# Putting the rows of the last mixture of experts at their tokens' places by indirect stores, read back by plain loads

## The edit

Each tile of the last mixture no longer stores its rows as they lie: GpSimd stores them by an indirect transfer (`pool_put`) to the places of their tokens and picks in ys. The first 128 rows of ys take the rows of the padding. The places (`DST`) come from the routing by one more block of columns in the matmul that inverts the positions, and three more VectorE instructions. The groups' rows are then read by one plain load of 256 KB each on SyncE's queue (`sp_got`) into eight buffers that lie in WX, where there were two buffers before, and `pool_post1` with its four gathers a group is gone. All strings of `ORDER` are new, in both phases. Semaphores whose use has ended are taken over for the new transfers. The first mixture's stores and gathers stay as they were. The diff, with the orders and small parts left out:

```diff
@@ -28,6 +28,8 @@
 NX = 4
 EARLY = (2, 3)
 LEFT = 5
+PUT = (2, 3)
+NU = 8
 T0 = tuple(sum(TLS[:k]) for k in range(len(TLS) + 1))
 WE_N = 512 + 4 + 128
@@ -169,83 +171,83 @@
 ORDER = {
     "one": {
         "pe":
...
@@ -571,6 +575,7 @@
         MB = [MoeBufs(Area(nc, b0 + s * bsize, BS - VS - W, s), "e") for s in range(NS)]
         WB = [TileBufs(Area(nc, b0 + s * bsize, BS - VS - W, s), Area(nc, b0 + (s + 1) * bsize - 512 * NX, 128 * NX, s)) for s in range(NS)]
         GZ = [v3(Area(nc, b0 + s * bsize + 4 * (BS - VS - W), W, f"q{s}")("gz", W)[:, :], NT) for s in range(NS)]
+        ROWS = [WX[:, 512 * i:512 * i + 512].rearrange("p (t k d) -> p t k d", t=NT, k=2) for i in range(NU)]
         W2 = {"f": WX, "g": X1f}
         PSt = es.enter_context(nc.psum_tensor("PS", [128, 8, 512], F32))
...
@@ -1747,30 +1754,24 @@
                 for t in range(NT):
                     j = k0 + 2 * t + k
                     gk = GK[h][:, j:j + 1] if y == "g" else PGb[:, 2 * (NT * G + t) + k, 1:2]
-                    i = e.scalar_tensor_tensor(out=acc[:, t, :], in0=GOT[G % 2][:, t, k, :], scalar=gk, in1=acc[:, t, :], op0=ALU.mult, op1=ALU.add)
+                    rows = ROWS[G % NU] if y == "g" else GOT[G % 2]
+                    i = e.scalar_tensor_tensor(out=acc[:, t, :], in0=rows[:, t, k, :], scalar=gk, in1=acc[:, t, :], op0=ALU.mult, op1=ALU.add)
                 i.then_inc(*(sig.inc(G, "q_two", y) if k else o.inc()))
-        def pool_got(e, s, G, y):
-
-            h = half_with(G, y)
-            k0 = 2 * NT * (G - groups_of(h, y)[0])
-            last = 1 if y == "f" else 2 + h
-            if y == "f":
-                e.wait_ge(*bk.now())
-            for q in range(T0[last + 1] - 2 * NS, T0[last + 1]):
+        def pool_got(e, s, G):
+
+            e.wait_ge(*bk.now())
+            for q in range(T0[NH] - 2 * NS, T0[NH]):
                 e.wait_ge(*l_y.landed(q))
             if G >= 2:
-                e.wait_ge(*sig.at(G - 2, "q_two", y))
-            elif y == "g":
-                e.wait_ge(*sig.at(NG - 2 + G, "q_two", "f"))
+                e.wait_ge(*sig.at(G - 2, "q_two", "f"))
             for t in range(NT):
                 for k in range(2):
                     if t or k:
                         yield
-                    j = k0 + 2 * t + k
-                    rows, at = (ys[h], POS[h][:, j:j + 1]) if y == "g" else (yf, POSb[:, 2 * (NT * G + t) + k:2 * (NT * G + t) + k + 1])
-                    e.indirect_dma_start(out=GOT[G % 2][:, t, k, :], out_offset=None, in_=rows,
-                                         in_offset=bass.IndirectOffsetOnAxis(ap=at, axis=0)).then_inc(*l_got.inc(G))
+                    j = 2 * (NT * G + t) + k
+                    e.indirect_dma_start(out=GOT[G % 2][:, t, k, :], out_offset=None, in_=yf,
+                                         in_offset=bass.IndirectOffsetOnAxis(ap=POSb[:, j:j + 1], axis=0)).then_inc(*l_got.inc(G))
         def dve_post0(e, s, G):
             sm, x1 = PO[s], X1[:, NT * G:NT * G + NT, :]
@@ -1851,16 +1852,9 @@
         def dve_post1(e, s, G):
             yield
-            e.wait_ge(*l_got.landed(NG + G))
+            e.wait_ge(*l_rows.landed(G))
             dve_two(e, G, xi(G), "g")
             yield
-
-        def pool_post1(e, s, G):
-            yield
-            yield from pool_got(e, s, G, "g")
-            yield
-
-
         def groups_of(half, y):
             a, b = [HTS[NH * "fg".index(y) + h] // NT for h in range(NH)]
@@ -1885,7 +1879,7 @@
             k = NH * "fg".index(y) + half
             e.wait_ge(*sig.at(k, "r_ids"))
             for j in range(2 * HTS[k]):
-                i = e.matmul(ps(0, 1)[:, 0:2 * TLS[k]], PB[k].row[:, j, :], PB[k].id[:, j, :, :].rearrange("p a q -> p (a q)"), j == 0, j == 2 * HTS[k] - 1)
+                i = e.matmul(ps(0, 1)[:, 0:PB[k].a * TLS[k]], PB[k].row[:, j, :], PB[k].id[:, j, :, :].rearrange("p a q -> p (a q)"), j == 0, j == 2 * HTS[k] - 1)
             i.then_inc(*sig.inc(k, "r_inv"))
             yield
             e.wait_ge(*sig.at(k, "r_tok"))
@@ -2002,7 +1996,9 @@
             e.tensor_scalar(P.id[:, :, 0, :], P.tile, c("part"), None, ALU.mult)
             tv = "p (t k) q -> p t k q"
             e.tensor_tensor(P.id[:, :, 1, :].rearrange(tv, k=2), P.tile.rearrange(tv, k=2), bc(bc(c("iota", 0, HT), 2, 2), 3, TILES),
-                            ALU.mult).then_inc(*sig.inc(k, "r_ids"))
+                            ALU.mult).then_inc(*(o.inc() if k in PUT else sig.inc(k, "r_ids")))
+            if k in PUT:
+                e.tensor_tensor(P.id[:, :, 2, :], P.tile, bc(c("iota", 1, 2 * HT + 1), 2, TILES), ALU.mult).then_inc(*sig.inc(k, "r_ids"))
             yield
             e.wait_ge(*sig.at(k, "r_e2"))
             e.tensor_scalar(R.m, R.e2, 1.0, None, ALU.add).then_inc(*o.inc())
@@ -2019,6 +2015,12 @@
             e.wait_ge(*sig.at(k, "r_inv"))
             e.tensor_copy(R.idf, ps(0, 1)[:, 0:TILES]).then_inc(*o.inc())
             e.wait_ge(*o.now())
+            if k in PUT:
+                to, none = R.ge[:, 0:TILES], R.ge[:, TILES:2 * TILES]
+                e.scalar_tensor_tensor(out=to, in0=ps(0, 1)[:, 2 * TILES:3 * TILES], scalar=128.0, in1=R.idf, op0=ALU.mult, op1=ALU.add)
+                e.scalar_tensor_tensor(out=none, in0=ps(0, 1)[:, 2 * TILES:3 * TILES], scalar=0.0, in1=c("iota", 0, TILES), op0=ALU.is_equal, op1=ALU.mult).then_inc(*o.inc())
+                e.wait_ge(*o.now())
+                e.tensor_tensor(DST[half], to, none, ALU.add)
             e.scalar_tensor_tensor(out=inv, in0=ps(0, 1)[:, TILES:2 * TILES], scalar=128.0, in1=R.idf, op0=ALU.mult, op1=ALU.add).then_inc(*sig.inc(k, "r_tok"))
             yield
@@ -2042,6 +2044,30 @@
+        def pool_put(e, s):
+
+            yield
+            for n_, q in enumerate(tiles_of(s, "g")):
+                half, i = part(q) - NH, q - T0[part(q)]
+                e.wait_ge(*sig.at(part(q), "r_tok"))
+                e.wait_ge(*sig.at(q, "t_y"))
+                e.indirect_dma_start(out=ys[half], out_offset=bass.IndirectOffsetOnAxis(ap=DST[half][:, i:i + 1], axis=0),
+                                     in_=WB[s].y[n_ % 2], in_offset=None).then_inc(*l_put.inc(q - T0[NH]))
+                yield
+
+        def sp_got(e):
+            yield
+            for G in range(NG):
+                half = half_with(G, "g")
+                if G == groups_of(half, "g")[0]:
+                    for q in range(T0[NH + half + 1] - 2 * NS, T0[NH + half + 1]):
+                        e.wait_ge(*l_put.landed(q - T0[NH]))
+                if G >= NU:
+                    e.wait_ge(*sig.at(G - NU, "q_two", "g"))
+                r = 128 + 2 * W * (G - groups_of(half, "g")[0])
+                e.dma_start(ROWS[G % NU], ys[half][r:r + 2 * W, :].rearrange("(t k p) d -> p t k d", k=2, p=128)).then_inc(*l_rows.inc(G))
+                yield
+
         def tiles_of(s, y):
             f = NH * "fg".index(y)
@@ -2116,12 +2139,10 @@
         def sp_stores(e, s):
             yield
-            for y in "fg":
-                for n_, q in enumerate(tiles_of(s, y)):
-                    e.wait_ge(*sig.at(q, "t_y"))
-                    rows = ys[part(q) % NH][place(q), :] if y == "g" else yf[128 * q:128 * q + 128, :]
-                    e.dma_start(rows, WB[s].y[n_ % 2]).then_inc(*l_y.inc(q))
-                    yield
+            for n_, q in enumerate(tiles_of(s, "f")):
+                e.wait_ge(*sig.at(q, "t_y"))
+                e.dma_start(yf[128 * q:128 * q + 128, :], WB[s].y[n_ % 2]).then_inc(*l_y.inc(q))
+                yield
         def pe_tiles(e, s, y, tiles, start):
             B = WB[s]
@@ -2204,7 +2225,7 @@
                     yield
                 e.wait_ge(*sig.at(q, "t_dn"))
                 if n_ >= 2:
-                    e.wait_ge(*l_y.landed(q - 2 * NS))
+                    e.wait_ge(*(l_y.landed(q - 2 * NS) if y == "f" else l_put.landed(q - 2 * NS - T0[NH])))
                 e.tensor_tensor(B.y[n_ % 2], ps(s, 0)[:, 0:128], w[:, 516:644], ALU.add).then_inc(*sig.inc(q, "t_y"))
                 yield
@@ -2395,7 +2416,7 @@
             e.wait_ge(*l_cst.done())
             sweep("one", "pool", e, pool_delta, pool_cross, pool_turnabout)
             in_order("last", "pool", [last(e, s, pool_across, pool_pre0, None, pool_attn1, pool_xattn1, pool_pre1) for s in range(NS)]
-                     + [posts(e, s, pool_post0, pool_post1) for s in range(2)] + [pool_fetch(e, s) for s in range(NS)])
+                     + [posts(e, s, pool_post0) for s in range(2)] + [pool_fetch(e, s) for s in range(NS)] + [pool_put(e, s) for s in range(NS)])
         @block.sync
         def _(e):
@@ -2415,7 +2436,7 @@
                 e.wait_ge(*sig.at(k, "turn", "t"))
             e.dma_start(WX[:, :], wf2).then_inc(*l_wh.inc())
             in_order("last", "sp", [sp_loads(e, s) for s in range(NS)] + [sp_stores(e, s) for s in range(NS)] + [sp_ctx(e)]
-                     + [sp_out(e), sp_rows(e), sp_back(e), sp_mix(e)])
```

(108 more changed lines are left out.)

56 lines of the change are left out of this document (1 added, 55 removed).

## The program it belongs to

```python
# x: 4096 x 128, after the first layer and the first parts of the second
gate_logits = xs @ Wg                                     # xs: the normalised tokens
weights, sel = jax.lax.top_k(gate_logits, TOP_K)          # TOP_K = 2 of 8 experts
weights = jax.nn.softmax(weights, axis=1)
h = jax.nn.relu(jnp.einsum('td,edf->etf', xs, W1) + b1[:, None, :])   # d 128, f 512
out_e = jnp.einsum('etf,efd->etd', h, W2) + b2[:, None, :]
picked = out_e[sel, tok[:, None]]
out = jnp.einsum('tk,tkd->td', weights, picked)
x = x + out
```

## Where the time went without the edit

| | |
|---|---|
| time, median of 3 (lowest to highest) | 2206.51 us (2203.98 to 2214.63) |
| profiled execution, span | 2203.8 us |
| TensorE matmul busy | 1897.0 us, 86% of the span |
| VectorE busy | 1541.1 us, 70% |
| ScalarE busy | 1220.5 us, 55% |
| GpSimd busy | 931.4 us, 42% |
| DMA, mean over the span | 50 GB/s |

### Its profile

The page is one execution under the profiler, slowest core; times in us unless marked ns, Lnnn a source line. Parts: engine busy times, 40 slices in busy tenths (PEclk is TensorE's granted clock), DMA queues, the critical chain, the costliest instruction groups (busy, mean ns, idle before and its releaser), DMA issues.

```text
span 2203.8 us, 67984 instructions
## 1 busy us (share of the span) xinstructions
PE 1897.0 (86%) x27216; PEld 1567.8 (71%) x27216; DVE 1541.1 (70%) x4317; ACT 1220.5 (55%) x2841; POOL 931.4 (42%) x1140
## 2 busy tenths in 40 slices
PE   6788898999988998899979778869499999999992
PEld 4666676767767777677757567768378888889981
DVE  7478688787887878789757656575597665864332
ACT  6346775577755686557856344434354554444551
POOL 2542336423354333543244535235574222226466
PEclk9999999999999999999999789979799999999996
DMA  4000000000000000000010032787210000107884
GB/s 148 6 6 2 1 2 6 6 1 2 2 6 5 2 2 2 6 6 2 2 40 7 15 79 60 213 167 219 88 37 20 7 7 4 47 23 191 229 226 119
DMA packets 98343, 110.72 MB, mean 50 GB/s; under 512 B 32048, under 2 KB 72496, under 8 KB 97520
## 3 DMA queue, kind: packets, MB, share of 16 engines
q1 hardware_dynamic: 88944, 87.73, 14.4%
q0 software_dynamic: 9088, 18.63, 3.5%
HBM read 89.73 MB, written 16.58 MB: 48 GB/s over the span
## 4 chain that ended last, share of the span: by engine, by line
PE 60%; DVE 16%; ACT 9%; issue 7%; POOL 5%; DMA 2%; POOLq 0%; SPq 0%; DVEq 0%; ACTq 0%
PE PS L2171 6%; PE PS L2150 5%; PE PS L1614 4%; PE PS L701 4%; PE PS L1620 4%; PE PS L1087 4%; POOL GOT L1772 3%; PE PS L1102 2%; PE PS L1076 2%; PE PS L1063 2%; PE PS L1187 2%; DVE mx L1081 2%; PE PS L1094 2%; PE PS L1204 2%; PE PS L1198 2%
## 5 line engine op out<-in xcount | busy, mean ns | idle before, releaser
L2185 ACT ACTIVATE wh<-PS,we 128x128 f32<-128x128 f32 x624 | 172.8, 382 | 188.8 <-PE PS L2150 188.2
L2039 POOL DMA_INDIRECT wx<-x,INV x156 | 151.9, 974 | 195.1 <-PE PS L2162 93.5
L1081 DVE TENSOR_REDUCE mx<-PS 128x8 f32<-128x512 f32 x256 | 174.9, 683 | 65.4 <-PE PS L1076 37.9
L667 POOL TENSOR_TENSOR xrs<-xrs,Cs 128x2 f32<-128x2 f32 x112 | 79.7, 712 | 323.9 <-DVE xrs L659 323.1
L1083 DVE TENSOR_TENSOR P<-PS,mx 128x512 f32<-128x512 f32 x256 | 176.9, 691 | 8.8
L2150 PE MATMUL PS<-wxT,we 128*128 128x128 f32 x1248 | 167.4, 280 | 12.2 <-issue 12.2
L1087 PE MATMUL PS<-Cs,P 128*128 128x128 f32 x1024 | 159.0, 288 | 19.9 <-ACT P L1509 13.9
L1650 ACT ACTIVATE eh<-PS 128x256 f32<-128x256 f32 x256 | 93.5, 384 | 131.1 <-PE PS L1614 129.6
L2150 PEld LDWEIGHTS PS<-wxT,we 128*128 128x128 f32 x1248 | 154.4, 195 | 15.7 <-issue 15.5
L1087 PEld LDWEIGHTS PS<-Cs,P 128*128 128x128 f32 x1024 | 119.7, 146 | 50.3 <-ACT P L1509 22.6
L1614 PE MATMUL PS<-exF,WX 128*128 128x256 f32 x512 | 149.7, 393 | 3.8 <-DVE X L1670 3.5
(11 more groups left out here) (357 smaller groups left out, 5103.8 us busy)
## 6 DMA issues: line engine op xcount, KB each, us to landing
we<-in_wf SPq DMA_DIRECT2D x78, 322.0 KB, 3.8
we<-in_wl SPq DMA_DIRECT2D x78, 322.0 KB, 3.8
yf<-wy SPq DMA_DIRECT2D x78, 64.0 KB
ys<-wy SPq DMA_DIRECT2D x78, 64.0 KB
R<-in_wa SPq DMA_DIRECT2D x1, 3072.0 KB, 14.7
wx<-x,INV POOLq DMA_INDIRECT x156, 4.1
X<-in_x SPq DMA_DIRECT2D x4, 512.0 KB, 14.9
WX<-in_wf SPq DMA_DIRECT2D x1, 2048.0 KB, 7.7
```

Of the source, the lines that this page charges most:

```text
L1081: e.tensor_reduce(A.mx[r], S3, AX, ALU.max).then_inc(*o.inc())
L2039: e.indirect_dma_start(out=WB[s].x[q // NS % NX], out_offset=None, in_=x1[k], in_offset=bass.IndirectOffsetOnAxis(ap=INV[k % NH][:, q - T0 ...
L2185: i = e.activation(B.h[:, 128 * f:128 * f + 128], ps(s, 1)[:, 128 * f:128 * f + 128], ACT.Relu, bias=w[:, 512 + f:513 + f])
```

## Forecast, written ahead of the run

TensorE was taken to pace the last mixture's tiles and GpSimd the tail behind them. 2206.5 us, less 21 for the tail, plus 10.5 for GpSimd's puts, gave 2196 us, 8 times in 10 between 2176 and 2212.

## Measured

Slower: a run takes 5.0% more time than it did.

The changed kernel took 2316.1 us (median of 4 runs, 2314.6 to 2325.5) against 2208.5 us for the kernel before. The ratio is 1.050, with a 95% interval of 1.047 to 1.053: 5% slower, outside the range that was forecast.

The account below looks back on a forecast made before the run.

Parts of the forecast that it names:

- The orders laid anew: New engine strings in the rest of the kernel: several microseconds either way, left at zero but for the range.
- The tail: Behind the last tile: last put, first plain load, six sums and the end take 21 us instead of 42.
- GpSimd's load on the tiles: Last mixture's tiles: 78 puts beside 78 fetches make TensorE wait, giving back 10 or 11 of the 21 us.
- The bound: Last mixture's tiles: 156 transfers of 1.25 us take 195 us, so no last put before 2172 us.
- The sum: Whole kernel: 2206.5 - 21 + 10.5 is 2196 us.
- A slower end: Tile stretch: a put costing 1.6 us adds another 27 us, kernel about 2223 us; slower had chance 0.12.

## Afterwards

### Why the prediction was wrong

**The orders laid anew: the step that failed.** Each engine runs its steps in a fixed sequence, written as a string, and the change came with new strings for every engine in both phases. The prediction put their cost at zero, with several microseconds either way. They are the main cause of the measured outcome. With only the first phase's four strings (TensorE, ScalarE, VectorE, GpSimd) put back, the changed kernel took 2225.7 us instead of 2316.1; the kernel before with only those new strings took 2290.3 us instead of 2205.4. So 85 to 90 of the 108 us come from a phase in which the change moves no work at all: every engine has the same number of instructions there. With the later strings put back too, as far as the new transfers allow, the changed kernel took 2211.8 us. The loss is then 90 us for the first phase's strings, 14 for the later ones, and 6 for the new transfers themselves (the kernel before took 2205.4 us beside these runs).

Most of the first phase's loss is in VectorE's sequence, whose new string alone cost the kernel before 70 us (2273.0 against 2203.0, first phase 1200.0 against 1131.6). A normalisation goes from VectorE to GpSimd and back, and with the new string VectorE comes to the second half directly behind the first in 32 of 112 places instead of 19. Its waits for that result of GpSimd grew from 16.7 to 29.8 us. In the whole phase TensorE's waits for VectorE doubled, from 50 to 100 us, and that covers the 47.7 us by which TensorE's idle time grew; the other 20.7 us of the phase's 68.4 are a longer busy time for the same matmuls, at a granted clock of 0.97 instead of 0.99. Which displaced step costs what was not isolated. Nor do the strings' costs add up one by one: GpSimd's new string alone lengthened the phase by 19.1 us, VectorE's alone by 68.4, all four together by 82.9, and putting TensorE's alone back made the changed kernel slower still (2334.1 us).

The steps had hardly moved. From old to new string, a step of VectorE's first phase was displaced by 1.04 places on average in a sequence of some 1,250, and by 3 or fewer in 95 cases of 100. The prediction gave no reason for the zero, and no measurement then told what so small a displacement costs.

**The new strings behind the first phase** cost too: from its end to the last mixture's first tile the changed kernel took 878.4 and 879.8 us with them, against 856.6 in the kernel before and 855.5 with the new transfers in the old strings.

**The tail: right.** 21 us instead of 42 were forecast for the stretch behind the last tile; 17.3 us were measured with the new orders and 19.3 with the old ones, from 42.6. With the new orders 4.6 us passed from the last row sum to the first of the six plain loads where 5.4 were put down, and 3.0 us from that load to the first sum where 3.8 were.

**GpSimd's load on the tiles: right in kind, too small in size.** The forecast gave back 10 or 11 us, because 78 fetches and 78 indirect stores (puts) of 1.25 us fill 195 us. In the old orders the tiles grew by 32.6 us (173.0 to 205.6), and in the new ones by 29.5. The bound was taken for the estimate: in the old orders 217.6 us passed from the first fetch (1971.4) to the start of the last put (2189.0). A put takes 0.99 us and a gap of 0.30, so 156 transfers need near 198 us. GpSimd then stood 13.7 us for row sums that weren't ready, since a fixed sequence lets no fetch pass a put that waits. And a put that comes late holds its buffer, the row sum that needs it, and work behind: VectorE's row sums stood 32.6 us for puts, TensorE 9.0 us for row sums, and once some 7 us, as it seems for weights whose load stood behind the puts' landing on SyncE's queue. In the changed kernel's own orders row sums stood for a put only once, 0.9 us, and the tiles took 202.5 us all the same; what holds them there is argued from GpSimd's load and was not taken apart. With only 16 tiles put by GpSimd and 62 stored plainly the tiles took 173.6 us and the kernel 2181.1 (0.992 of the kernel before, 0.989 to 0.995). That run leaves the 62 tiles' rows out of their places, so it shows what the puts cost beside the tiles and not a gain that can be had.

Of the 64 gathers that the change takes away, 28 stood in the tail and 36 ran beside the tiles. So GpSimd went there from 114 indirect transfers to 156. Before, its work and gaps took 79% of the stretch and TensorE was idle for 13 us of 184; with the puts in the old orders they took 93%, and TensorE was idle for 34 us of 211.

The Trainium skill, in "DMA: Bandwidth & Descriptors", section "SWDGE vs HWDGE vs iDMA", states that GpSimd's own cores compute the descriptors of each transfer that it issues. The 0.95 to 0.99 us of GpSimd's time for each fetch and put fit that; no run here takes them apart.

**The sum.** The new transfers in the old orders took 2211.8 us, 1.004 of the kernel before (1.002 to 1.006), where the forecast for the same, with orders at zero, was a gain of 10 us. A slower end was given a chance of 0.12 and priced by a put of 1.6 us; puts cost 0.99 and 0.30, so the kernel came out slower, but not in that way.

### What to carry to other kernels

Where every engine runs a fixed sequence, a new sequence is a change of its own: time it alone first, in the old code. How far its steps moved says little; look at where an engine reaches work that isn't ready. Before work is given to an idle-looking engine, add up what it must issue in that one stage, each issue with its gap: here 79% of the stage left TensorE 13 us idle, and at 93% the tiles took 19% longer. A calculated lower bound is not the time. Replacing indirect loads on the tail by indirect stores beside the tiles cut the tail from 42.6 to 19.3 us here, and the tiles took all of it back; it can pay only where the issuing engine has room for the stores.

### What was not expected of the hardware

A displacement of VectorE's instructions by about one place on average cost 70 us, 3% of the kernel, with identical work. And putting back one engine's old sequence beside three new ones made the kernel slower still (2334.1 against 2316.1 us): here the sequences were good or bad as a set. TensorE's granted clock was lower where it waited more: 0.96 instead of 0.99 over the first phase, with 199.5 us idle instead of 141.6, and 0.92 instead of 1.00 in the tile stretch of the run with the new transfers in the old orders, with 34 us idle of 211 instead of 13 of 184.
